# Value projections of the 16-head layers that write only their own heads' columns

**Profiler page.** One profiled execution on the slowest core, in us unless ns is written; L12 is line 12 of the kernel. 1 busy time (PEld: TensorE's weight loads), 2 busy tenths in 40 slices (PEclk: granted clock), 3 DMA queues, 4 the chain that ended last, 5 costly groups with the idle time before them and its releaser, 6 DMA issues.

```text
span 750.1 us, 18735 instructions
## 1 busy us (share of the span) xinstructions
PE 578.9 (77%) x5775; PEld 480.3 (64%) x5775; DVE 541.9 (72%) x2104; ACT 394.2 (53%) x1004; POOL 293.4 (39%) x345
## 2 busy tenths in 40 slices
PE   0882664886799999869998464997999847899980
PEld 0761222774689989736666354996566646899980
DVE  4798896788977777857888663777698885456670
ACT  0574782883344444336665043784666623667750
POOL 4802361000000000044562557666777526764442
PEclk9995695997799999958999657999899985899995
DMA  6027005000000000000000122452400022232323
GB/s 176 23 50 299 2 2 178 9 2 8 8 18 18 21 21 14 0 1 2 3 3 2 38 78 74 124 174 80 133 2 3 3 75 66 68 85 66 123 61 98
DMA packets 48112, 41.52 MB, mean 55 GB/s; under 512 B 12414, under 2 KB 42652, under 8 KB 47772
## 3 DMA queue, kind: packets, MB, share of 16 engines
q1 hardware_dynamic: 43420, 30.79, 14.3%
q0 software_dynamic: 4608, 9.68, 3.8%
HBM read 24.19 MB, written 16.24 MB: 54 GB/s over the span
## 4 chain that ended last, share of the span: by engine, by line
PE 54%; DVE 20%; issue 6%; POOL 5%; ACT 4%; DMA 2%; SPq 0%; POOLq 0%; DVEq 0%; ACTq 0%
PE ps L1764 11%; PE ps L1169 8%; PE ps L1774 5%; PE ps L769 4%; POOL expert_rows L1844 3%; PE ps L779 2%; PE ps L792 2%; PE ps L1188 2%; PE ps L1186 2%; PE ps L1187 2%; PE ps L817 2%; PE ps L785 2%; DVE hs_col L938 1%; DVE space L933 1%; PE ps L1745 1%
## 5 line engine op out<-in xcount | busy, mean ns | idle before, releaser
L1764 PE MATMUL ps<-space,xT 128*128 128x128 f32 (+1 forms) x800 | 107.7, 284 | 0.0
L629 POOL TENSOR_SCALAR xn<-x,moments,rstd 128x128 f32<-128x128 f32 x32 | 25.4, 796 | 209.5 <-DVE rstd L620 207.9
L1764 PEld LDWEIGHTS ps<-space,xT 128*128 128x128 f32 (+1 forms) x800 | 100.2, 196 | 0.1
L1326 DVE SCALAR_TENSOR_TENSOR x<-ps,ew,x 128x128 f32<-128x128 f32 x272 | 76.4, 344 | 28.2 <-PE ps L1169 25.0
L1844 POOL DMA_INDIRECT expert_rows<-sent,slot x64 | 62.1, 971 | 62.0 <-DVE slot L1565 43.7
L1611 DVE TENSOR_TENSOR space<-sg,ps 128x256 f32<-128x256 f32 x120 | 41.4, 372 | 52.9 <-PE ps L1774 44.7
L1169 PE MATMUL ps<-w_dn,space 128*128 128x128 f32 x544 | 73.0, 282 | 4.6 <-DVE space L1342 4.5
L1857 POOL DMA_INDIRECT expert_results<-space,b_to x62 | 59.4, 957 | 42.1 <-DVE b_to L1606 28.2
L1169 PEld LDWEIGHTS ps<-w_dn,space 128*128 128x128 f32 x544 | 69.0, 193 | 10.2 <-DVE space L1342 5.4
L1221 ACT ACTIVATE space<-ps 128x512 f32<-128x512 f32 x64 | 38.3, 598 | 58.3 <-PE ps L1188 57.9
L1694 ACT COPY xT<-w_block 128x512 f32 (+1 forms) x80 | 55.9, 698 | 16.0 <-issue 11.8
(11 more groups left out here) (308 smaller groups left out, 1485.7 us busy)
## 6 DMA issues: line engine op xcount, KB each, us to landing
expert_rows<-w_block SPq DMA_DIRECT2D x2, 2700.0 KB, 11.5
space<-expert_rows SPq DMA_DIRECT2D x80, 67.5 KB
x_split<-expert_results SPq DMA_DIRECT2D x16, 256.0 KB, 3.7
w_block<-in_L_ffn_w_dram SPq DMA_DIRECT2D x2, 1024.0 KB, 6.7
space<-in_L_ffn_w_dram SPq DMA_DIRECT2D x32, 64.0 KB, 1.9
space<-in_L_ffn_W_dram SPq DMA_DIRECT2D x32, 64.0 KB, 2.1
space<-in_L_ffn_W_dram SPq DMA_DIRECT2D x8, 176.0 KB, 2.5
w_block<-in_L_ffn_w_dram SPq DMA_DIRECT2D x2, 512.0 KB, 8.6
```

Of the source, the lines that this page charges most:

```text
L1326: last = dve.scalar_tensor_tensor(x[:, t, :], ps[:, BANK_Y[g % 2], P * j:P * j + P], ew[:, t, bass.ds(n.n, 1)], x[:, t, :], ALU.mult, ALU.add)
L1764: last = pe.matmul(ps[0:size, bank[s % 2], P * c:P * c + P], b_w[:, s % 2, W * k + off:W * k + off + size], b_xT[:, s % 2, :], start=True, ...
```

**Starting point.**

| | before |
|---|---|
| time, median of 3 runs | 756.75 us (752.46 to 760.1) |
| span of the profiled execution | 750.1 us |
| TensorE matmul busy | 578.9 us (77%) |
| TensorE weight load busy | 480.3 us (64%) |
| VectorE busy | 541.9 us (72%) |
| ScalarE busy | 394.2 us (53%) |
| GpSimd busy | 293.4 us (39%) |
| share of TensorE in the chain that ended last | 54%, of it line 792: 2% |

**Computes.**

```python
# x: (32, 64, 128), context: (32, 64, 96)
def _L3_xattn_ref(x, context, w_q, b_q, w_k, b_k, w_v, b_v, w_o, b_o):
    q = x @ w_q + b_q
    k = context @ w_k + b_k
    v = context @ w_v + b_v                 # split into 16 heads of 8
    ...
    scores = jnp.einsum('bqhd,bkhd->bhqk', q, k) * scale
    weights = jax.nn.softmax(scores, axis=-1)
    out = jnp.einsum('bhqk,bkhd->bqhd', weights, v).reshape(B, Lq, D)
    return out @ w_o + b_o
x = x + jnp.tanh(g_xattn[3]) * _L3_xattn_ref(_layernorm(x), ctx_768, ...)
```

**Change tried.** The first tile of each layer (`i.t` is 0) makes its products as before, over all 128 columns, zeros included. Every later tile takes only the 64 columns of its own set from the dense weights `wv`, in eight runs of eight, and writes them to the same columns of PSUM; the other columns keep what the first tile left there.

```diff
                     for b in range(2):
                         for j in range(2):
-                            last = pe.matmul(A.p_v[LEN * j:LEN * j + LEN, P * b:P * b + P], ctxT[:, i.t, LEN * b:LEN * b + LEN],
-                                             even_odd[:, A.L - 2, j, :], start=True, stop=True)
+                            rows, cols = slice(LEN * j, LEN * j + LEN), slice(P * b, P * b + P)
+                            src, to = even_odd[:, A.L - 2, j, :], A.p_v[rows, cols]
+                            if i.t:
+                                src, to = (v.rearrange("p (a e c) -> p a e c", e=2, c=HEAD)[:, :, j, :] for v in (wv, to))
+                            last = pe.matmul(to, ctxT[:, i.t, LEN * b:LEN * b + LEN], src, start=True, stop=True)
                     last.then_inc(v_projected, 1)
```

**Outcome.** About level: a run takes 0.45% more time than it did.

The change made the kernel slower by a little: 759.01 us against 756.22 us (medians of 20 runs each, 754.23 to 761.83 and 751.85 to 760.1). The ratio is 1.0045, with a 95% interval of 1.0026 to 1.0063, so some 3.4 us, where 3.6 us less had been forecast.

A forecast was written before the change was run, and what follows sets the result against it. TensorE was taken to bound the attention stages' steady part, with VectorE nearly full; of 0.2 us freed per tile, 0.12 counted, 30 times, 3.6 us less. Forecast 753 us, between 748 and 758.

The forecast's parts named there:

- The cost of the narrow products: Value projection after a layer's first tile: group of eight 64-column products estimated at 0.37 to 0.4 us instead of 0.59.
- The feared rival: Columns in runs of eight stream below half rate: some 18 us lost, 774 us; slower by over 1% given 0.08.
- The gain per tile: Third and fourth layers' attention: about 0.12 us of 0.2 freed per tile, 30 times, 3.6 us.
- Nothing is added: Whole change: instructions stay 256, and vector and scalar copies read the same 256 columns, so no added cost.
- with a slower TensorE, give a little more: Third layer's first tiles: slower TensorE there makes the narrow products save a little more; no size given.

**Why the prediction was wrong.**

**The cost of the narrow products: right.** The estimate was 0.37 to 0.4 us for the projection's group of eight instead of 0.59; the chain shows 0.38. Each takes 222 ns where a wide one took 273. The feared rival, that columns taken in runs of eight stream at a lower rate, did not appear.

**The gain per tile: mis-sized.** Of the 0.2 us that the projection frees in a tile, the forecast counted on 0.12, because VectorE is nearly full and because the transposes behind the projection wait for ScalarE's exponential. The step that failed was this "I count on about 0.12 us of the 0.2 in a tile", 3.6 us in all. A plain tile took 4.38 us after and 4.39 before: nothing. Both steady parts together gave 0.8 us. The forecast had seen that the transposes wait for the exponential, but had not added up the loop that this wait closes: from the end of one tile's second transposes 0.04 us to ScalarE's copy, 0.48 until the exponential starts, 1.06 of exponential, 0.06 to the next transposes, and then 0.65 + 0.20 + 0.28 + 0.58 + 0.44 + 0.59 of TensorE's groups to the second transposes' end. That is 1.64 + 2.74 = 4.38 us, the whole period. In the kernel before, this loop had room: the weight load of the transposes came 0.20 us after the exponential's end, with the change 0.05 us after it; the forecast had read the exponential as what released that load before, too. The projection freed 0.21 us, and the six groups behind it took 2.74 us where they had taken 2.54. That this comes of the wait is shown by cutting the loop: with the exponential taken ahead of ScalarE's copy, the six groups took 2.57 us and the period fell to 4.21 us with the narrow products and only to 4.37 with the wide ones. So the freed time was real, and the loop through ScalarE had taken it up, not VectorE, which kept up with 4.21 us a tile and so had at least 0.18 us of room. Why TensorE's groups take longer behind that wait is not shown.

**The clock: left out.** "Nothing is added" was true of the instructions, and of the start of the third layer the forecast said that its first tiles, "with a slower TensorE, give a little more". That step failed too: the change takes work away from TensorE at the start of a layer, where its clock is at half, and the clock stays there longer. This is the main cause of the slowdown: with the change a run had a mean granted clock of 0.859 (20 runs), that is 213 us at half clock, in the kernel before 0.867 (31 runs), 201 us. In the profiled executions, one of each kernel, the rise can be seen: in all six layer starts of three kernels with narrow products from the second tile on, the clock rose to full 16.1 to 18.5 us after the first tile's transposes; in the six starts of three kernels with wide products in those tiles it rose after 7.4 to 12.8 us in five of six, and after 16.7 in the other. The first scores to the fifth took 19.8 us on average in the one case and 18.5 in the other, so 2.6 us for the two layers. With the wide products kept in the first six tiles and the narrow ones used after them, the slowdown was gone: 755.67 against 756.39 us, a ratio of 0.9973 (0.9947 to 0.9999), where the whole change has 1.0045, and the mean clock was 0.867 as before. And where both kinds entered the third layer at full clock, because TensorE had been kept busy ahead of it, the clock fell to half again with the narrow products (0.50 from 342 to 350 us) and stayed full with the wide ones.

The Trainium skill, page "TensorE: Matmul & The Clock Gate", section "Part 1: The HAM clock gate", says that the throttled state is the default and that activity releases it. The traces agree for the layer starts above: early products run at a granted clock of 0.50, and it rises while TensorE works. The same section advises that the penalty of the ramp is under 1% of a typical kernel's span. No run here prices the whole ramp; what the change added to it was under 1%, but the gain that it stood against was smaller, and by the mean clock of 0.867 the kernel is at half clock for about a quarter of its span.

**What stays open.** The 2.6 us lost at the two starts, less the 0.8 us gained in the steady parts, make 1.8 us; the 12 us more at half clock, at 0.19 to 0.26 us each as the runs of one kernel show, make 2.3 to 3.1 us, less the 0.8 some 2 (an estimate). The mean times differ by 2.2 us; the measured ratio says 3.4, between 2.0 and 4.8. The narrow products in tiles 1 to 5 alone gave 1.0022 (0.9996 to 1.0047), and the two halves of the change together don't make up the whole but for the edges of their intervals. In three of four traces with narrow products in the late tiles, the clock also fell sooner behind the third layer's last scores, 7 to 8 us after them; in the fourth it was 15 us, and with wide late tiles 10 to 17 us. In the profiled pair the time from those scores to the layer's last output product grew by 2.7 us with the change, from 18.6 to 21.4 us. Whether the change causes that was not tried; the kernel with narrow products only from the seventh tile on has the early fall in its trace as well, and is not slower. And with the exponential taken sooner, the mean clock over ten runs was no lower with the narrow products than with the wide ones (0.867 and 0.865), though in the traces it rose later at both starts; why is not known.

**What to carry to other kernels.**

An instruction's saving on a busy engine is worth what the next closed loop leaves: add up the round trip through the other engines, wait by wait, and compare it with the period before counting a gain. And where TensorE starts a stage at half clock, look at when the clock rises before trimming its work there: here, trimming only where the clock was already full and leaving the first tiles as they were turned 0.45% slower into 0.27% faster. One trace per kernel is too little for this; the mean clock of many runs tells more.

**What the runs showed of the hardware.**

The busy row does not tell the clock. With the narrow products TensorE was shown busy for 7.39 of 8 us while the granted clock stayed at 0.50; with the wide ones, in the same place of the pipeline of the pair that entered the layer at full clock, it was busy for 7.29 of 8 us at 1.00. The clock also fell while TensorE worked: in the kernel of that pair with the narrow products it was full until 341.9 us and half after it, and between the layer's first transposes and that moment TensorE's longest idle stretch was 1.16 us. Products whose moving columns and PSUM columns come in runs of eight f32 ran as fast as the contiguous estimate had it, 0.38 us for eight of 64 columns; an instruction took 222 ns, and one over 64 contiguous columns, in the attention product, 219 ns.
